# Routed experts in plain fp32: stationary weights, moving tokens, three weight buffers, loop written out

## The diff under test

The three fp32r products become one plain fp32 matmul each, and the splits of rows, weights and hidden values go. For gate and up the weights are stationary and 256 tokens move. The 176 hidden values are cut in 112 and 64 (`F_MAIN`, `F_TAIL`; before, for the down product, 88 and 88): the main part of gate, the main part of up, and both tails side by side (`tail_sb`, copied by VectorE) are three stationary operands, each for two halves of D. The hidden values come out with tokens on the free axis, as the down product needs them, so their transposes go. The weights are used where they land, in a ring of three buffers. `w_down` comes in three transfers. The loop over experts is written out, the loop of the third row tiles stays. `gate_sb` and `h_sb` now lie in `x_tok`, so the first of them waits until `x_tok` has been stored.

The removed lines of TensorE, ScalarE and VectorE stand in the kernel above.

```diff
-        h_sb, at = part(at, 2, F_EXP)
-        assert at <= OVER - ZERO
+        third_raw, at = part(at, DC * GU + 2 * D)
+        gates, at = part(at, E + 1, ST)
+        xe, at = part(at, 2, DC * MAIN)
+        tail_sb, at = part(at, 2, DC * P)
+        assert at <= OVER
+        gate_h = x_tok[:, :, :].rearrange("p i d -> p (i d)").rearrange("p (k r n) -> p k r n", k=2, r=2)
+        gate_sb, h_sb = gate_h[:, 0], gate_h[:, 1]
+
...
             s = f[layer]
             ins = (s["in0"], s["in1"])
+            gus = (s["gu0"], s["gu1"], s["gu2"])
+            dns = (s["dn0"], s["dn1"], s["dn2"])
             row_view = rows_of[:, 0:MAIN, :].rearrange("e (p m) d -> e p (m d)", m=ST)
-            def gate_up(e, par, early=False):
-                if early:
+            def gate_up(e):
+                if e >= RING:
+                    sp.wait_ge(s["eu_mm"], e - RING + 1)
+                elif e < 2:
                     sp.wait_ge(s["wlo"], e + 2)
-                else:
-                    sp.wait_ge(s["ewlo"], e - 1)
-                sp.dma_start(raw[:, 1 - par, 0:DC * GU],
-                             w_gate_up[bass.ds(e, 1)].rearrange("o p n -> p (o n)")) \
-                    .then_inc((s["raw1"], s["raw0"])[par], 16)
-            def down(e, par, early=False):
-                if not early:
-                    sp.wait_ge(s["edlo"], e - 1)
-                sp.dma_start(raw[0:F_HALF, 1 - par, DC * GU:EW],
-                             w_down[bass.ds(e, 1)].rearrange("o p n -> p (o n)")) \
-                    .then_inc((s["dn0"], s["dn1"])[par], 16)
-            def rows(e, par, early=False):
-                if not early:
+                sp.dma_start(weights_in[e % RING][:, 0:DC * GU], w_gate_up[e]).then_inc(gus[e % RING], 16)
+            def down(e):
+                if e >= RING:
+                    sp.wait_ge(s["dn_mm"], e - RING + 1)
+                elif e == RING - 1:
+                    sp.wait_ge(s["zeroed"], 1)
+                w = weights_in[e % RING][:, DC * GU:]
+                for to, of in down_pieces(w, w_down[e]):
+                    sp.dma_start(to, of).then_inc(dns[e % RING], 16)
+            def rows(e):
+                if e >= 2:
                     sp.wait_ge(s["t_mm"], e - 1)
                     sp.wait_ge(s["taken"], e - 1)
-                sp.dma_start(rows_in[:, par].rearrange("p m d -> p (m d)"),
-                             row_view[bass.ds(e, 1)].rearrange("o p n -> p (o n)")).then_inc(ins[par], 16)
+                sp.dma_start(rows_in[:, e % 2].rearrange("p m d -> p (m d)"), row_view[e]).then_inc(ins[e % 2], 16)
             for e in range(2):
-                gate_up(e, e, early=True)
-                down(e, e, early=True)
+                gate_up(e)
+                down(e)
+            if layer == 0:
+                sp.wait_ge(cleared, CLEARED)
+            gate_up(2)
+            down(2)
             sp.wait_ge(sent, 16 * TILES * TOP_K * (layer + 1))
             for e in range(2):
-                rows(e, e, early=True)
+                rows(e)
             sp.wait_ge(s["x"], TILES // 2)
             sp.dma_start(sums[0][0:TOK, :].rearrange("(i p) d -> p i d", p=P), x_tok[:, :, :]) \
                 .then_inc(x_stored, 16)
-            for e in range(2):
-                rows(e + 2, e)
-                gate_up(e + 2, e)
-                down(e + 2, e)
-            with sp.Fori(1, E // 2 - 1) as k:
-                for par in range(2):
-                    e = 2 * k + par
-                    rows(e + 2, par)
-                    gate_up(e + 2, par)
-                    down(e + 2, par)
+            for e in range(2, 4):
+                rows(e)
+                gate_up(e + 1)
+            for e in range(4, E + 1):
+                if e < E:
+                    rows(e)
+                if e + 1 < E:
+                    gate_up(e + 1)
+                if e > 4:
+                    down(e - 2)
+            down(E - 1)
...
+            def hidden_part(out, weights, par, part, n):
+                tails = tail_sb[:, par]
                 for c in range(DC):
+                    x = slice(c * MAIN, c * MAIN + n)
+                    last = nc.tensor.matmul(out, stationary(weights, tails, c, part), xe[:, par, x], start=c == 0,
+                                            stop=c == DC - 1)
+                return last
+            def gate_up(e):
+                par = e % 2
+                w = weights_in[e % RING]
+                pe.wait_ge((s["gu0"], s["gu1"], s["gu2"])[e % RING], 16 * (e // RING) + 16)
+                pe.wait_ge(s["tails"], e + 1)
+                pe.wait_ge(s["thi"], e + 1)
+                if e >= 2:
+                    pe.wait_ge(s["h"], e - 1)
+                hidden_part(bank[2 + par][0:F_MAIN, 0:MAIN], w, par, 0, MAIN)
+                hidden_part(bank[2 + par][:, MAIN:2 * MAIN], w, par, 2, MAIN).then_inc(s["eg_mm"], 1)
+                hidden_part(bank[4 + par][0:F_MAIN, 0:MAIN], w, par, 1, MAIN).then_inc(s["eu_mm"], 1)
+            def down_rows(e):
+                par = e % 2
+                w = weights_in[e % RING][:, DC * GU:]
+                pe.wait_ge((s["dn0"], s["dn1"], s["dn2"])[e % RING], 48 * (e // RING) + 48)
+                if e == 0:
+                    pe.wait_ge(s["zeroed"], 2)
+                pe.wait_ge(s["h"], e + 1)
+                if e >= 2:
+                    pe.wait_ge(s["copied"], ST * (e - 1))
+                for m in range(ST):
+                    of = slice(m * D, (m + 1) * D)
+                    x = slice(m * P, (m + 1) * P)
+                    nc.tensor.matmul(bank[6 + par][:, of], h_sb[0:F_MAIN, par, x], w[0:F_MAIN, 0:D], start=True, stop=False)
+                    x = slice(MAIN + m * P, MAIN + (m + 1) * P)
+                    last = nc.tensor.matmul(bank[6 + par][:, of], h_sb[0:F_MAIN, par, x], w[0:F_MAIN, D:2 * D],
+                                            start=False, stop=True)
                 last.then_inc(s["dn_mm"], 1)
+            turn_rows(0)
+            turn_rows(1)
+            for e in range(E):
+                gate_up(e)
+                if e + 2 < E:
+                    turn_rows(e + 2)
+                if e:
+                    down_rows(e - 1)
...
+            def copy_rows(e):
                 act.wait_ge(s["t_mm"], e + 1)
+                if e >= 2:
+                    act.wait_ge(s["eu_mm"], e - 1)
+                nc.scalar.activation(xe[:, e % 2, :], bank[e % 2][:, :], ACT.Copy).then_inc(s["thi"], 1)
+            def silu(e):
+                act.wait_ge(s["eg_mm"], e + 1)
+                if e == 0:
+                    act.wait_ge(x_stored, 16 * (layer + 1))
+                if e >= 2:
+                    act.wait_ge(s["h"], e - 1)
+                nc.scalar.activation(gate_sb[:, e % 2, :], bank[2 + e % 2][:, :], ACT.Silu).then_inc(s["gate"], 1)
+            def copy_result(e):
+                par = e % 2
+                act.wait_ge(s["dn_mm"], e + 1)
+                act.wait_ge(s["taken"], e + 1)
+                if e >= 2:
+                    act.wait_ge((s["out0"], s["out1"])[par], 16 * ST * (e // 2))
+                for m in range(ST):
+                    nc.scalar.activation(rows_out[:, par, m, :], bank[6 + par][:, m * D:(m + 1) * D], ACT.Copy,
+                                         scale=gates[:, e, m:m + 1]).then_inc(s["copied"], 1)
+            copy_rows(0)
+            copy_rows(1)
+            for e in range(E):
+                if e >= 2:
+                    copy_result(e - 2)
+                silu(e)
+                if e + 2 < E:
+                    copy_rows(e + 2)
+            landed = weights_in[(E - 3) % RING]
+            assert (E - 3) % RING == 2 and (E - 2) % RING == 0
...
+            def tails(e):
+                dve.wait_ge((s["gu0"], s["gu1"], s["gu2"])[e % RING], 16 * (e // RING) + 16)
+                if e >= 2:
+                    dve.wait_ge(s["eu_mm"], e - 1)
+                nc.vector.tensor_copy(side_by_side(tail_sb[:, e % 2]), tails_of(weights_in[e % RING])) \
+                    .then_inc(s["tails"], 1)
+            def hidden(e):
+                par = e % 2
+                dve.wait_ge(s["gate"], e + 1)
+                dve.wait_ge(s["eu_mm"], e + 1)
+                if e >= 2:
+                    dve.wait_ge(s["dn_mm"], e - 1)
+                if e == 0:
+                    dve.wait_ge(s["zeroed"], 2)
+                nc.vector.tensor_tensor(h_sb[0:F_MAIN, par, 0:MAIN], gate_sb[0:F_MAIN, par, 0:MAIN],
+                                        bank[4 + par][0:F_MAIN, 0:MAIN], ALU.mult)
+                nc.vector.tensor_tensor(h_sb[0:F_TAIL, par, MAIN:2 * MAIN], gate_sb[0:F_TAIL, par, MAIN:2 * MAIN],
+                                        bank[2 + par][F_TAIL:P, MAIN:2 * MAIN], ALU.mult).then_inc(s["h"], 1)
+            tails(0)
+            tails(1)
+            take(0)
+            take(1)
+            for e in range(E):
+                hidden(e)
+                if e + 2 < E:
+                    tails(e + 2)
```

(116 more changed lines are left out.)

275 lines of the change are left out of this document (39 added, 236 removed).

## What the kernel has to compute

```python
# x2d: (1024, 256); E = 32 experts, F = 176, TOP_K = 6, CAP_FACTOR = 2
scores = softmax(x2d @ wg_router.T); topk_w, topk_idx = top_k(scores, TOP_K)   # topk_w normalised
C = CAP_FACTOR * (T * TOP_K // E)                                   # 384 slots per expert
xe = zeros((E, C, D)).at[flat_idx, safe_pos].add(x_rep)             # tokens to slots
g = einsum('ecd,edf->ecf', xe, w_gate)
u = einsum('ecd,edf->ecf', xe, w_up)
ye = einsum('ecf,efd->ecd', silu(g) * u, w_down)
y = sum(ye[flat_idx, safe_pos] * topk_w)                            # back to tokens
return y + (silu(x2d @ ws_gate) * (x2d @ ws_up)) @ ws_down          # shared expert
```

## The kernel as it stood

| | |
|---|---|
| time, median of 3 runs (lowest to highest) | 1026.32 us (1022.38 to 1028.13) |
| the profiled execution, span (no other time is given for it) | 1025.6 us |
| busy over the span: PE, PEld | 777.9 us (76%), 652.9 us (64%) |
| busy over the span: DVE, ACT, POOL | 631.4 us (62%), 528.8 us (52%), 433.4 us (42%) |
| DMA | 130.93 MB, mean 128 GB/s |
| stages with routed experts (first to last scatter-add) | 186.5 to about 351 us, 822.5 to about 989 us |

### Profiler output for the unedited kernel

One profiled execution on the slowest core, in us unless ns is written; L12 is line 12 of the kernel. 1 busy time (PEld: TensorE's weight loads), 2 busy tenths in 40 slices (PEclk: granted clock), 3 DMA queues, 4 the chain that ended last, 5 costly groups with the idle time before them and its releaser, 6 DMA issues.

```text
span 1025.6 us, 17930 instructions
## 1 busy us (share of the span) xinstructions
PE 777.9 (76%) x4492; PEld 652.9 (64%) x4492; DVE 631.4 (62%) x2105; ACT 528.8 (52%) x1607; POOL 433.4 (42%) x340
## 2 busy tenths in 40 slices
PE   4886492998888507689999989999568389898941
PEld 3453371888877405467887778888456388787830
DVE  4445641767766375679768679676554267676622
ACT  2231131777766333666666666676123277676721
POOL 2000676566666522223123123120077367666651
PEclk9898695999999757999999999999869699999955
DMA  9944444798988530000000000000043579898755
GB/s 347 425 180 164 153 167 164 209 225 218 223 211 200 96 118 1 1 1 0 2 1 1 2 1 1 1 2 1 16 150 143 176 197 232 217 222 209 182 91 160
DMA packets 65591, 130.93 MB, mean 128 GB/s; under 512 B 8132, under 2 KB 36420, under 8 KB 63872
## 3 DMA queue, kind: packets, MB, share of 16 engines
q1 hardware_dynamic: 41104, 93.87, 27.4%
q0 software_dynamic: 24432, 36.44, 17.3%
HBM read 75.35 MB, written 54.92 MB: 127 GB/s over the span
## 4 chain that ended last, share of the span: by engine, by line
PE 36%; DVE 16%; issue 15%; DMA 14%; POOL 9%; ACT 6%; SPq 1%; DVEq 1%; POOLq 1%; ACTq 1%
POOL token_rows L1738 7%; PE bank L319 6%; DMA raw<-in_w_gate_up 6%; PE bank L321 5%; PE bank L320 5%; DMA over<-token_rows 3%; PE bank L841 3%; PE bank L806 3%; PE bank L830 2%; PE bank L521 2%; DVE over L1626 2%; PE bank L640 2%; PE bank L818 2%; DMA slot_rows<-over,row_ids 1%; DVE halves L1460 1%
## 5 line engine op out<-in xcount | busy, mean ns | idle before, releaser
L319 PE MATMUL bank<-halves 88*128 88x256 f32 (+2 forms) x548 | 191.5, 349 | 32.8 <-DVE halves L1460 16.2
L321 PE MATMUL bank<-halves 88*128 88x256 f32 (+2 forms) x548 | 172.1, 314 | 0.0
L320 PE MATMUL bank<-halves 88*128 88x256 f32 (+2 forms) x548 | 171.8, 314 | 0.0
L1738 POOL DMA_INDIRECT token_rows<-xn,slot_ids x96 | 96.7, 1007 | 145.2 <-issue 88.9
L319 PEld LDWEIGHTS bank<-halves 128*128 128x128 f32 (+1 forms) x548 | 107.3, 196 | 53.3 <-issue 38.0
L320 PEld LDWEIGHTS bank<-halves 128*128 128x128 f32 (+1 forms) x548 | 108.1, 197 | 1.1
L321 PEld LDWEIGHTS bank<-halves 128*128 128x128 f32 (+1 forms) x548 | 107.1, 195 | 1.1
L1115 ACT ACTIVATE over<-bank 128x128 f32<-128x128 f32 x192 | 50.4, 278 | 70.6 <-PE bank L321 70.6
L1442 DVE TENSOR_TENSOR over<-over,bank 128x176 f32<-128x176 f32 x128 | 42.7, 333 | 71.8 <-ACT over L995 70.5
L1840 POOL TENSOR_TENSOR over<-over 128x512 f32<-128x512 f32 x16 | 20.5, 1284 | 141.6 <-DVE over L1594 141.6
L1138 ACT ACTIVATE over<-over,nb,rqs 128x256 f32<-128x256 f32 (+1 forms) x128 | 72.6, 578 | 10.3 <-DVE nb L1614 10.3
(11 more groups left out here) (221 smaller groups left out, 2064.8 us busy)
## 6 DMA issues: line engine op xcount, KB each, us to landing
raw<-in_w_gate_up SPq DMA_DIRECT2D x64, 352.0 KB, 3.9
over<-token_rows SPq DMA_DIRECT2D x64, 320.0 KB, 3.1
token_rows<-over SPq DMA_DIRECT2D x10, 1536.0 KB, 22.8
raw<-in_w_down SPq DMA_DIRECT2D x64, 176.0 KB
over<-in_w_qkv_b SPq DMA_DIRECT2D x1, 4096.0 KB, 12.4
raw<-in_w_shared SPq DMA_DIRECT2D x6, 384.0 KB, 4.9
w_out_b_sb<-in_w_out_b SPq DMA_DIRECT2D x1, 2048.0 KB, 25.4
raw<-in_w_gate_up POOLq DMA_DIRECT2D x5, 352.0 KB, 4.4
```

Source lines behind the costliest of these rows:

```text
L319: nc.tensor.matmul(out, hi, rhs_lo, start=start, stop=False)
L320: nc.tensor.matmul(out, lo, rhs_hi, start=False, stop=False)
L321: return nc.tensor.matmul(out, hi, rhs_hi, start=False, stop=stop)
L1738: nc.gpsimd.indirect_dma_start(out=token_rows, out_offset=bass.IndirectOffsetOnAxis(ap=slot_ids[:, i, k:k + 1], axis=0), in_=xn[:, xn_tile ...
```

## Timing with the edit

The kernel now needs 5.1% more time.

The changed kernel takes 1084.1 us, median of 4 runs (1073.8 to 1095.9), against 1026.3 us before: 1.051 times as long (95% interval 1.044 to 1.058). It is slower, where 996 us was forecast; the time lies outside the range. The multiples in this document leave out executions in a slower state of the chip (here the one of 1095.9 us, further on five of the ten of the kernel before with its loop written out), so they differ a little from the quotients of the medians, which is 1.056 here.

A forecast was written before the change was run, and what follows sets the result against it. The DMA engines were taken to bound the expert loop at 4.8 us: 0.4 us less for 62 expert steps, 25 us, plus 6 us from filling and draining, gave 1026 - 31 = 995 us; predicted 996 us, range 966 to 1018 us.

The forecast's parts named there:

- the wait for the rows: Expert loop after the change: no wait for row transfers counted; TensorE, VectorE and ScalarE leave the path, DMA is left.
- the plain fp32 product: Expert matmuls on TensorE: about 0.21 us for 256 columns; ten of them and four transposes make 2.5 us an expert.
- the 4.8 us: Expert period after the change: DMA 4.6 us, about 0.1 for shorter runs, and an allowance for adds that must land.
- the term for which the forecast allowed 0.1 us: Expert loop: scatter-adds must land before a row buffer is free again, allowed for in taking 4.8 us.
- What bounded the kernel before: Expert loop before, 5.2 us: TensorE sets part with 4.2 us in a chain through ScalarE and VectorE; DMA busy 4.6 us.
- The pieces of w_down: Loads of w_down in three pieces with shorter runs: about 0.1 us more DMA time an expert.
- Filling and draining: Pipeline ends of each layer, without splits and transposes of hidden values: about 3 us saved a layer, 6 us in all.
- The clock as the way to the slow side: Expert loop: half-busy TensorE's clock halves, 2.5 us become 5.0, period 5.5 us, 1045 us; chance of slower overall 0.09.

## Review

### Why the prediction was wrong

The change was forecast to save 30 us (996 us); it cost 58 us (1084.1 us against 1026.3). The main cause is the order in which SyncE requests the transfers: with the requests reordered and nothing else changed the kernel took 1010.8 us. Beside it, a plain fp32 product costs twice what was taken for it.

**The step that failed: the wait for the rows was put at nothing.** The forecast counted TensorE, DMA and GpSimd each by itself, found TensorE, VectorE and ScalarE off the path, and took the longest of what was left, DMA with 4.8 us an expert. That holds only if every transfer is requested early enough. But the changed loop requests the weights of expert e + 1 ahead of the rows of expert e + 1, and these weights wait until gate and up of expert e - 2 have freed a buffer of the ring. The rows' own buffer is free an expert earlier. In the trace, rows were requested at 242.69 us into a buffer that the transposes at 235.89 had emptied; they took 5.3 us to land, and TensorE stood still for the last 2.2 us of that. The next rows, requested at 247.59, had had a free buffer since about 242.2. SyncE waited 57.6 of 100 us for TensorE's gate and up products with those requests behind it. So the period was 5.92 us, where TensorE has work for 4.75. With the requests for rows (and for `w_down`) moved ahead of the gate and up weights the kernel took 1010.8 us with a period of 4.81 us: the order alone costs 73 us, more than the whole loss, and the time with the order mended lies inside the stated range (966 to 1018 us).

**The term that was mis-sized: the plain fp32 product.** The forecast took 0.21 us for 256 columns from a timeline group of four matmuls in 1.02 us, and read four products. They were two: each plain fp32 `matmul` of the program is two records (the down products: 4 calls x 64 experts = 256, against 2 x (176 + 80) = 512 records). One costs 0.43 us, as six calls of gate and up in 2.60 us show, and TensorE needs 4.75 us an expert, not 2.5; that is more than the 4.2 us of the split fp32r products and transposes before. The count could have been seen ahead: in attention B the output projection is 16 heads x 8 tiles = 128 calls, and the profile's page of the kernel before has 256 matmuls for it. The Trainium skill, "FP8 and Floating Point Precision", TensorE Precision Notes, gives four passes for true fp32; the traces agree roughly, with 0.43 us for 256 columns against 0.12 us for one fp32r matmul, 3.6 times as long.

**How much each is worth.** With half of every contraction left out, so that the products are as short as the forecast took them at full clock, the changed kernel's period fell from 5.92 only to 5.66 us, still above the 5.18 us of before. Two things held it there. The rows' transfer was still part of the chain, and TensorE, standing still for 4 to 5 us in each pair of experts, was granted a clock of 0.78, at which its pieces of the chain took 48.9 us for ten pairs of experts instead of an estimated 28.4. Without that the period would have been some 4.7 to 5.0 us, also an estimate. So the size of the product and the order are not simply added: with the order mended, half products bring the period from 4.81 only to 4.72 us, close to the forecast's 4.8 us.

**Right number, weak reason: the 4.8 us.** The forecast laid it mainly on the DMA engines, busy 0.89 of the stretch before. With the order mended the share is 0.99 and TensorE is busy without a gap; leaving most of `w_down`'s loads out (204 instead of 232 GB/s, share 0.94) left the period at 4.81 us. TensorE's 4.75 us, which the forecast did not have, set it, and that this is near 4.8 is luck. With half products the same loads left out changed nothing either (4.78 against 4.72 us); there ScalarE waits 51 of 100 us for the adds to land, the term for which the forecast allowed 0.1 us. Whether the adds would land sooner with less other traffic was not tried.

**What bounded the kernel before.** The forecast held that TensorE set part of the period. With one fp32r product instead of three the kernel before ran a period of 5.11 us instead of 5.18 and took 0.995 times as long; its clock fell from 1.00 to 0.76, and TensorE's busy time only from 106 to 81 of 120 us. With a plain product in place of the three it took 1.009 times as long. Both are small, so TensorE's work was at most a small part of what the period hung on. The gain of the version with the order mended, 5.18 to 4.81 us, therefore comes mainly from something else that the change brought: the splits and the transposes of hidden values that left the chain, or the third weight buffer (with two, the landing of gate and up weights was the largest item in the chain of waits of the kernel before, 22% of 200 to 320 us, and 31% with one product). None of these was tried by itself.

**The pieces of w_down.** They were expected to cost DMA time, 0.1 us an expert. In the changed kernel they cost 25 to 29 us, 1084.1 against 1054.7 us with one transfer, as issue time of SyncE between two requests for rows (1.29 us against 0.43); with the order mended one transfer gave 1011.3 against 1010.8 us, nothing.

**Filling and draining.** They were forecast to save 6 us. With the order mended the two stretches of experts shrank by 24.2 us, as forecast (25 us), but the rest of the span grew by 7.0 us. The first add came 5.0 us earlier in the changed kernel and 0.8 us earlier with the order mended, and in the kernel before and three variants of it, it came between 183.9 and 188.4 us, so no saving in the filling is shown. The end of the expert loop lost: the third row tile's transpose stood ahead of the last expert's down product and waited for its transfers. With these exchanged too the way from the first add to the last was 4.8 and 4.6 us shorter in the two blocks, and the kernel took 1002.7 us, 0.976 times before against 0.979.

**The clock as the way to the slow side.** The forecast named it as the strongest rival: TensorE half busy, its clock down, 5.5 us a period. In the changed kernel it did not come, since TensorE was not half busy: in 200 to 320 us the granted clock was 0.99, where 1.00 is 2.4 GHz. With half products in the changed order TensorE was busy for 75 of 120 us, and there it did come: a clock of 0.78 and a period of 5.66 us. The loop written out was neutral (1.000 times before, 0.994 to 1.005).

### What to carry over

When a change moves the requests of several buffers into one in-order queue, write beside each request which event frees its buffer and sort them by that event; one request that waits an iteration longer holds up every request behind it. Count matmul records against the calls of the program before pricing a data type. A sum of busy times gives a floor for the period, and only following one buffer round its loop gives the period.

### What the runs showed of the hardware

- GpSimd's issue of a scatter-add takes 1.55 us (median) in every run without the splits, and 1.63 to 1.89 us in those with them (first adds of the even experts, in the first block), where VectorE is busy for 66 to 71% of the stretch instead of 22 to 30%. The cause was not tested.
- The share of DMA time can stay near 1 while fewer bytes move: 0.99 at 232 GB/s and 0.94 at 204 GB/s, with the same period of 4.81 us. The fewer bytes are those of `w_down`.
- Cutting TensorE's work in the kernel before from three products to one brought its granted clock from 1.00 to 0.76 in 200 to 320 us (1.00 is 2.4 GHz, the lower level is 1.2 GHz), and its busy time fell only from 106 to 81 us.
